# Windowed attention as an unrolled pipeline, with the mask and the maxima as rows of the scores' operands

**Trace summary.** How to read it: one execution, slowest core, us unless ns; L and a number is a source line. 1 busy time by engine, 2 the same in 40 slices (tenths; PEclk the granted TensorE clock), 3 DMA queues, 4 the chain that set the end, 5 groups by cost and what they waited for, 6 DMA issues and landing times. The chain is left out here.

```text
span 2312.3 us, 35473 instructions
## 1 busy us (share of the span) xinstructions
PE 1519.6 (66%) x11691; PEld 1147.4 (50%) x11722; DVE 1324.5 (57%) x3139; ACT 844.9 (37%) x1476; POOL 465.8 (20%) x471
## 2 busy tenths in 40 slices
PE   5996499991388846927885542388829999971062
PEld 2554377771256546815652322287717777761041
DVE  4554455443477637755775775766654666658610
ACT  3552154540156622204664930122204555530020
POOL 0000232210300004740002200177710000000175
PEclk8998699996599957968997565599968999975586
DMA  2000222224132131223220003011130000032054
GB/s 62 14 1 1 52 62 67 61 57 76 41 85 72 36 127 31 53 56 88 74 62 10 1 1 124 4 50 53 51 94 1 0 0 0 1 113 64 10 119 72
DMA packets 164382, 112.39 MB, mean 49 GB/s; under 512 B 19313, under 2 KB 156729, under 8 KB 163346
## 3 DMA queue, kind: packets, MB, share of 16 engines
q1 hardware_dynamic: 145712, 77.12, 13.0%
q0 software_dynamic: 13328, 20.99, 4.1%
q10 hardware_dynamic: 5202, 12.51, 1.8%
HBM read 48.55 MB, written 25.95 MB: 32 GB/s over the span
## 5 line engine op out<-in xcount | busy, mean ns | idle before, releaser
L2376 ACT ACTIVATE bil_pr<-psum,bil_nm 128x256 f32<-128x256 f32 x256 | 107.3, 470 | 133.8 <-DVE bil_nm L2404 133.8
L2404 DVE TENSOR_REDUCE bil_nm<-psum 128x2 f32<-128x512 f32 x128 | 88.2, 689 | 97.3 <-PE psum L2282 97.0
L2282 PE MATMUL psum<-bil_ut,bil_tq 128*128 128x256 f32 x512 | 135.0, 387 | 0.0
L2724 POOL DMA_INDIRECT ec_xg<-ec_tokens,ec_idx_u x32 | 31.6, 986 | 506.4 <-DVE ec_idx_u L2703 496.9
L206 PE MATMUL psum<-tok_feat,tok_w 101*116 101x512 f32 x224 | 105.2, 613 | 21.5 <-DVE tok_feat L329 10.8
L1264 DVE TENSOR_REDUCE l0mha_nm<-psum 128x2 f32<-128x512 f32 x128 | 87.2, 689 | 44.3 <-PE psum L1025 43.9
L808 DVE TENSOR_REDUCE win_nm<-psum 120x8 f32<-120x960 f32 x64 | 72.8, 1158 | 66.3 <-PE psum L536 64.7
L1264 DVE TENSOR_REDUCE l1mha_nm<-psum 128x2 f32<-128x512 f32 x128 | 87.0, 688 | 40.4 <-PE psum L1025 40.2
L2282 PEld LDWEIGHTS psum<-bil_ut,bil_tq 128*128 128x128 f32 x512 | 93.1, 192 | 17.4 <-issue 7.4
L1488 ACT ACTIVATE l2moe_hid<-l2moe_hp 128x512 f32<-128x512 f32 x72 | 45.3, 629 | 151.8 <-DVE l2moe_hp L1727 151.8
L729 POOL TENSOR_TENSOR win_parts<-win_qk,win_zero 128x512 bf16<-128x512 f32 x16 | 16.6, 1038 | 411.0 <-ACT win_qk L662 411.0
(11 more groups left out here) (661 smaller groups left out, 4179.3 us busy)
## 6 DMA issues: line engine op xcount, KB each, us to landing
win_qs<-win_parts SPq DMA_DIRECT2D x96, 64.0 KB
win_ks<-win_parts SPq DMA_DIRECT2D x96, 64.0 KB
l0mha_qs<-l0mha_parts SPq DMA_DIRECT2D x96, 64.0 KB, 2.7
l0mha_ks<-l0mha_parts SPq DMA_DIRECT2D x96, 64.0 KB, 2.6
l1mha_qs<-l1mha_parts SPq DMA_DIRECT2D x96, 64.0 KB, 2.7
l1mha_ks<-l1mha_parts SPq DMA_DIRECT2D x96, 64.0 KB, 2.6
l2moe_got<-l2moe_out SPq DMA_DIRECT2D x8, 512.0 KB, 7.2
ec_wd<-in_ec_down SPq DMA_DIRECT2D x16, 256.0 KB
```

Source lines behind the costliest of these rows:

```text
L2282: mm = pe.matmul(PS[:, h % 4, q * L:(q + 1) * L], tq[p][:, h, q * P:(q + 1) * P], ut[p][:, :], start=True, stop=True)
L2376: i = act.activation(pr[h % 4][:, q, :], PS[:, h % 4, q * L:(q + 1) * L], ACT.Exp, bias=nm[:, h, q:q + 1])
L2404: dve.tensor_reduce(nm[:, h, :], PS[:, h % 4, :].rearrange("q (j c) -> q j c", j=2), AX.X, ALU.max, negate=True).then_inc(s["mx"], 1)
```

**Old kernel.**

| what | value |
|---|---|
| time, median of 3 runs | 2312.83 us (2312.68 to 2320.57) |
| profiled execution, its own time | 2314.81 us |
| its span in the trace | 2312.3 us |
| TensorE busy | 1519.6 us (66%), 11,691 instructions |
| VectorE busy | 1324.5 us (57%) |
| ScalarE busy | 844.9 us (37%) |
| GpSimd busy | 465.8 us (20%) |
| granted clock of TensorE, mean | 0.827 |

**Reference program.**

```python
def _L0_attn_ref(x, ln_g, ln_b, w_in, b_in, w_out, b_out):   # x: 16 x 256 x 128
    starts = np.arange(0, L - 20 + 1, 10)
    idx = starts[:, None] + np.arange(20)
    segs = x[:, idx].reshape(B * S, 20, C)
    normed = _layernorm(segs, ln_g, ln_b)
    segs_out = normed + _mha(normed, w_in, b_in, w_out, b_out)    # 8 heads of 16
    ...                                       # windows added back, divided by their count
h = h + _L0_attn_ref(_layernorm(h, axis=-1), ...)
h = h + _L0_ffn_ref(...)      # attention, then 1 of 8 experts per token
h = h + _L1_attn_ref(...)     # attention over 256 tokens
h = h + _L1_ffn_ref(...)      # ternary weights, 8-bit activations
h = h + _L2_attn_ref(...)     # state space, as a convolution
h = h + _L2_ffn_ref(...)      # 2 of 8 experts per token
h = h + _L3_attn_ref(...)     # bilinear attention
h = h + _L3_ffn_ref(...)      # experts that choose tokens
```

**Change tried.** The windowed attention is written out as 23 steps, in each of which five batches are at different points: batch i + 5 is projected, i + 2 has its row scores, i its column scores, i - 1 its sums, i - 2 its output. The stacks of queries and keys have five buffers and 12 more partitions: six rows of window membership against the mask, and six for the maxima's three bf16 parts of either half of the tiles. The mask differs between the two halves, so keys are held twice, and VectorE copies the second from the first. SyncE's queue moves the maxima into the stack in two transfers per batch. The weights and the constant rows are loaded beside the second normalization, which is unrolled. A copy of the tokens by ScalarE goes, since their buffer is now eight deep.

```diff
-                    def scores(n, row, shift, stationary, moving):
-                        for h in range(2):
-                            bank = 2 * (n % 2) + h
-                            pe.matmul(PS[0:WT, bank, 0:4 * WT], sel[:, row(2 * n + h), :],
-                                      shift[:, :, :].rearrange("p j c -> p (j c)"), start=True, stop=False)
-                            for j in range(4):
-                                o = window_offset(j)
-                                mm = pe.matmul(PS[0:WT, bank, j * WT:(j + 1) * WT],
-                                               stationary[:, 2 * n + h, o:o + WT],
-                                               moving[:, 2 * n + h, o:o + WT], start=False, stop=(j == 3))
+                    def row_scores(b, h):
+                        n = b * NH + h
+                        if h == 0:
+                            pe.wait_ge(s[f"stacks{b % 5}"], (b // 5 + 1) * STACK_DMAS)
+                            pe.wait_ge(s["copied"], b + 1)
+                        if n >= 2:
+                            pe.wait_ge(s["mx"], n - 1)
+                        for j in four:
+                            o = window_offset(j)
+                            mm = pe.matmul(PS[0:WT, h % 2, j * WT:(j + 1) * WT], qs[b % 5][0:MASKED, h, o:o + WT],
+                                           ks[b % 5][j // 2][0:MASKED, h, o:o + WT], start=True, stop=True)
+                        mm.then_inc(s["st_ps"], 1)
+                    def column_scores(b, h):
+                        n = b * NH + h
+                        if h == 0:
+                            pe.wait_ge(s[f"maxed{b % 5}"], (b // 5 + 1) * 32)
...
+                    for i in steps:
+                        for h in range(NH):
+                            if there(i + 2):
+                                row_scores(i + 2, h)
+                            if there(i):
+                                column_scores(i, h)
...
+                    def exponentials(b, h):
+                        act.wait_ge(s["stt_ps"], b * NH + h + 1)
...
+                    def give_maxima(b):
+                        sp.wait_ge(s["mt"], b + 1)
+                        for y in two:
+                            sp.dma_start(qs[b % 5][MASKED + 3 * y:MASKED + 3 * y + 3, :, HOP * y:HOP * y + 2 * WT],
+                                         mt[b % 2][:, 2 * y:2 * y + 2, :]).then_inc(s[f"maxed{b % 5}"], 16)
...
+                    for i in steps:
+                        if there(i + 4):
+                            sp.wait_ge(s["parts"], i + 5)
+                            if there(i - 1):
+                                sp.wait_ge(s["stt_ps"], i * NH)
+                            for g in range(3):
+                                stack(i + 4, g)
+                        if there(i + 1):
+                            give_maxima(i + 1)
+                        if there(i + 4):
+                            for g in range(3, 6):
+                                stack(i + 4, g)
+                        if there(i - 2):
+                            store(i - 2)
...
+                    def copy_keys(b):
+                        dve.wait_ge(s[f"stacks{b % 5}"], (b // 5 + 1) * STACK_DMAS)
+                        if there(b - 5):
+                            dve.wait_ge(s["stt_ps"], (b - 4) * NH)
+                        dve.tensor_copy(ks[b % 5][1][0:STACK, :, :], ks[b % 5][0][0:STACK, :, :])\
+                            .then_inc(s["copied"], 1)
```

Elsewhere, the separate blocks in which GpSimd clears a stage's semaphores (two in the first expert layer, one each in the second, the bilinear attention and the experts that choose) are folded into the block that turns variances into scales. In the expert layers, GpSimd takes a product and, in the second layer, a sum; ScalarE weighs the rows that come back last; and the weights' loads are issued in another order:

```diff
-    ln_scales(nc, t, "bil_ln")
...
-        s.restart(nc)
+        ln_scales(nc, t, "bil_ln", clear=(s,))
...
+                if not first_layer:
+                    pool.tensor_tensor(t.H[:, :, :], t.H[:, :, :], t.U[:, :, :], ALU.add).then_inc(s["summed"], 1)
+                pool.drain()
+                for c in range(CH):
+                    k0, k1 = c * n_, (c + 1) * n_
+                    pool.wait_ge(s["onehots"], c + 1)
+                    pool.tensor_tensor(marks[:, k0:k1, 0, :], at_tile[:, k0:k1, :],
+                                       block_no[:, k0:k1].unsqueeze(2).broadcast_to([P, n_, tiles]), ALU.mult)\
+                        .then_inc(s["blocks"], 1)
...
+                for c in range(CH):
+                    act.wait_ge(s[f"back{c}"], 16 * ntop)
+                    j = ntop - 1
+                    for i in range(c * n, (c + 1) * n):
+                        w = act.activation(got[:, j, i, :], got[:, j, i, :], ACT.Copy, scale=gate[j][:, i:i + 1])
+                    w.then_inc(s["weighed"], 1)
...
-                if not first_layer:
-                    dve.tensor_tensor(t.H[:, :, :], t.H[:, :, :], t.U[:, :, :], ALU.add)
```

More of the change, by code:

```diff
@@ L119, in _ @@
                 def _(pool):
-                    for sem in clear.s.values():
-                        pool.sem_clear(sem)
+                    for sems in clear:
+                        for sem in sems.s.values():
+                            pool.sem_clear(sem)
 def tokenizer(nc, t, a, ctx):
@@ L479, in windowed_attention @@
+            ln_scales(nc, t, "ln_a", clear=(s,))
             w = attention_weights(nc, loop, a, "win")
-            two = range(2)
+            two, four, five = range(2), range(4), range(5)
+            MASKED, ALL = STACK + 2 * WT // WIN, STACK + 2 * WT // WIN + 6
             gb, cover = lb("gb", [P, 2]), lb("cover", [P, 2])
-            us, own = [lb(f"us{i}", [P, 2, D]) for i in two], [lb(f"own{i}", [P, L]) for i in two]
-            ut, qk = [lb(f"ut{i}", [P, L]) for i in two], [lb(f"qk{i}", [P, 2, L]) for i in two]
@@ L487, in windowed_attention @@
+            parts = [lb(f"parts{i}", [P, 3, 2, L], BF16) for i in two]
+            qs = [lb(f"qs{i}", [ALL, NH, L], BF16) for i in five]
+            ks = [[lb(f"ks{i}_{y}", [ALL, NH, L], BF16) for y in two] for i in five]
             v = [lb(f"v{i}", [WT, 4, NH, HS]) for i in two]
+            nm = [lb(f"nm{i}", [WT, 4, NH]) for i in two]
+            nmrest, nms = lb("nmrest", [WT, 4, NH]), lb("nms", [WT, 4, P], BF16)
+            mt = [lb(f"mt{i}", [3 * NH, 4, WT], BF16) for i in two]
+            pt = [lb(f"pt{i}", [WT, NH, 4, WT]) for i in two]
@@ new lines, in windowed_attention, with _ @@
+            with nc.Block() as block:
+                @block.sync
+                def _(sp):
+                    sp.dma_start(masks[STACK:ALL, :, :], a["c_win_rows"]).then_inc(s["masks"], 16)
+                    for dst, src in loads:
+                        sp.dma_start(dst[tuple(slice(None) for _ in dst.shape)], src).then_inc(s["weights"], 16)
+                    sp.wait_ge(s["masks16"], 1)
+                    for k in five:
+                        for n, buf in enumerate((qs[k], ks[k][0], ks[k][1])):
+                            sp.dma_start(buf[STACK:ALL, :, :], masks16[STACK:ALL, n, :].unsqueeze(1)
+                                         .broadcast_to([ALL - STACK, NH, L])).then_inc(s["rows"], 16)
+                @block.scalar
+                def _(act):
+                    act.wait_ge(s["masks"], 16)
+                    act.activation(masks16[STACK:ALL, :, :], masks[STACK:ALL, :, :], ACT.Copy)\
+                       .then_inc(s["masks16"], 1)
+                @block.gpsimd
+                def _(pool):
+                    pool.memset(zero[:, :], 0.0)
+                    pool.memset(nms[:, :, :], 0.0)
+                    for p in two:
+                        pool.memset(v[p][:, :, :, :], 0.0)
+                    pool.drain()
+                    for p in two:
+                        pool.memset(v[p][:, :, :, HD:HD + 1], 1.0)
+                    pool.drain()
+                    pool.nop().then_inc(s["filled"], 1)
+                @block.vector
+                def _(dve):
+                    for k in range(NT // 8):
+                        for i in range(8 * k, 8 * k + 8):
+                            dve.tensor_scalar(t.U[:, i, :], t.H[:, i, :], t.MEAN[:, i:i + 1], t.RSTD[:, i:i + 1],
+                                              ALU.subtract, ALU.mult)
+                        dve.drain()
+                        for i in range(8 * k, 8 * k + 8):
+                            dve.bn_stats(t.BN[:, i, :], t.U[:, i, :])
@@ L504, in _, with transpose_tokens @@
                 def _(pe):
-                    def transpose_tokens(b, p):
+                    def transpose_tokens(b):
                         pe.wait_ge(s["u"], b + 1)
-                        if exists(b - 2):
-                            pe.wait_ge(s["v"], b - 1)
-                        for h in range(2):
-                            mm = pe.transpose(PS[:, 4 + p, h * P:(h + 1) * P], us[p][:, h, :], t.ident[:, :])
+                        if there(b - 1):
+                            pe.wait_ge(s["qk"], b)
+                        for h in two:
+                            mm = pe.transpose(PS[:, 4, h * P:(h + 1) * P], us[b % 2][:, h, :], t.ident[:, :])
@@ L514, in project_queries_keys @@
+                    def project_queries_keys(b):
```

(157 more changed lines are left out.)

337 lines of the change are left out of this document (133 added, 204 removed).

**Predicted.** TensorE set the windowed loop's pace, with SyncE's queue the next limit. Gains of 45 (loop), 8 (prologue) and 12 us (blocks, additions) less 10 (filling) sum to 55 us: 2258 us predicted, range 2236 to 2288.

**Effect.** The edit saved 3.6% of the run time.

| what | before | after |
|---|---|---|
| time, median of 4 runs | 2315.23 us (2312.68 to 2320.57) | 2233.77 us (2228.49 to 2236.51) |
| ratio, 95% interval | | 0.9642 (0.9614 to 0.9671) |
| profiled execution, its own time | 2314.81 us | 2231.07 us |
| its span in the trace | 2312.3 us | 2229.3 us |
| mean granted clock of TensorE | 0.827 | 0.824 |

What follows compares the result with a forecast made beforehand.

Steps and rivals of the forecast that it cites:

- the loop's: Windowed attention's loop: a batch falls from 16.04 to 13.2 us; 16 x 2.8 = 45 us less.
- the expert layers': Expert layers move additions off VectorE; together with five folded semaphore-clearing blocks, allowed 12 us less, priced by no row.
- the selector's products: Windowed loop, TensorE: the product ahead of every head's scores goes; sixteen per batch make 3.4 us.
- next limit: Windowed loop: SyncE's queue, twelve stacks and four stores 11.2 us, with two transfers of maxima 12.4 us per batch.
- the figure forecast for TensorE: Windowed loop: TensorE's share per batch falls to about 15.0 - 3.4 = 11.6 us.
- Prologue and filling: Windowed attention's start: loads beside the second normalization, about 8 us less; deeper pipeline delays first column scores, some 10 back.
- the folded blocks: Five separate blocks that clear semaphores go; unpriced, within the 12 us allowed together with the additions.
- Additions off VectorE: Expert layers: additions move off VectorE, counted as a gain within the 12 us allowed together with the blocks.
- The rival: Windowed loop: SyncE waits in order for maxima without overlap, step 19 us, kernel 2350 us; chance of slower 0.04.

**Why the time came out below the forecast.**

The direction and the main mechanism held; the time lay below the range because two terms were sized too small, the loop's and the expert layers'. A part of the latter had the wrong sign, which took back about 4 us.

- **Main cause, as forecast: the selector's products.** The forecast was that 3.4 us per batch of TensorE's work goes ahead of the scores, and that TensorE had set the pace. Without these products, and nothing else changed, the kernel took 2267.58 us, 46.5 us less than before: more than half of the 81.5 us measured. The rest of the new windowed attention serves to bring the mask and the maxima in without the products; put whole into the kernel before, it gained 49.6 us.
- **The loop: the right limit and step, but for too many batches.** The forecast named the right next limit, SyncE's queue, summed its transfers to 12.4 us, took 13.2 us "with gaps and in-order waits", and multiplied the gain by all 16 batches: 45 us. Where the queue set the pace, the step was indeed 13.2 us (nine turns of the queue with all eighteen transfers of a batch, 118.8 us). There was luck in it: the queue had hardly a gap, and the turns grew because single stacks took 1.0 to 1.7 us to issue instead of 0.60; and in the sum the maxima were too low (1.60 us, not 1.24) and the stores too high (3.07, not 3.73). The step that failed is to count every batch at this pace. The queue had begun to stack 24 us ahead of the first copy of maxima, with five buffers to fill, had no stores at first and stood 2.9 us with nothing to issue (from 295.0), so the first five steps went at TensorE's pace, 11.6 us (TensorE busy 29.18 of 30 us between 300 and 330); the last two, 10.6 us each, had no stacks left to issue. So fifteen steps took 185.6 us, 51.7 us less than before. Their mean of 12.4 us equals the forecast's sum by coincidence. (The step before was 15.94 us from one copy of the maxima to the next; the forecast's 16.04 was one of two alternating distances of stores.)
- **The queue as the limit in the middle of the loop: shown.** With three of a batch's four stores left out of the kernel after, the step fell to 11.6 us there too, the figure forecast for TensorE, which was then busy 29.46 of 30 us; the kernel took 2224.23 us, 9.5 us less. The Trainium skill ("DMA: Bandwidth & Descriptors", section "Issuing engines are not separate DMA queues") calls the time an engine needs to start a DMA usually small relative to the DMA itself. For one stack that holds here (0.60 of 2.5 us to landing); with eighteen transfers in line on one queue, the measurement decides: their issue times set the step in the middle of the loop.
- **Prologue and filling: right within 1 us each.** Forecast were 8 us less and 10 us given back. The first transpose came 7.1 us earlier and the first column scores 3.8 us later, so the filling gave back 10.9. The new windowed attention alone, put into the kernel before, took 2264.48 us, 49.6 us less, where these terms and the loop's made 43 (45 - 10 + 8).
- **The expert layers: the second term, and the step that failed most.** The forecast was "no row prices these, I allow 12 us together", for the folded blocks and the additions. Outside of the windowed attention 32 us were gained. Most of it is a part of the change that the forecast never counted: ScalarE used to issue the experts' weights ahead of the small constants, and TensorE waited for the last of these; now the constants go first and TensorE doesn't wait. With this order, and without TensorE's wait, the kernel that was otherwise as before took 2291.6 us, 22.5 us less, by its trace 10.4 in either expert layer. The trace of before could have priced it: TensorE's first transpose in the first expert layer stood idle until a constant landed that took 12.7 us. With the weights issued behind it, the same constant took 2.2.
- **Additions off VectorE: the wrong sign.** They were counted as a gain. GpSimd takes 8.79 us for the sum that VectorE does in 4.43, and VectorE stands meanwhile: one normalization of 0.33 us took 9.60 beside it. Beside GpSimd's product, a comparison on VectorE took 3.06 us instead of 1.35. The Trainium skill ("SBUF — State Buffer", section "Who interferes with whom") says that VectorE's second pair of ports is GpSimd's only one, held exclusively, and that an operation that needs it waits for the whole of the other's instruction; the trace agrees, with 9.60 us beside 8.79. With sum and product back on VectorE and all else as after, the second expert layer came to its first gather 8.5 us sooner and then took 4.3 us longer for its gathers. The whole kernel took 2228.96 us, and the kernel after beside it 2233.25, which the runs' scatter does not separate.
- **The rival did not occur.** A step of 19 us would have needed SyncE to stand waiting for the maxima and hold up the stacks behind them. In the nine full turns its queue had one gap of over 0.2 us, of 0.37; TensorE waited for the maxima's landing, five times between 300 and 420 us, 6.6 us together.

What remains is about 9 us (81.5 - 49.6 - 22.5), or about 13 with the 4 us that the moved sum and product cost. Its cause stays open. The traces point at two places, which were not run alone: folded semaphore blocks (from the variance's first step to the first normalized row of the first expert layer 3.75 us, before 6.75) and the second expert layer's end, where ScalarE took half of the weighing of the returned rows (21.0 us, before 24.7, to the next stage's scales).

**What to carry to other kernels.**

Once a product is taken off the engine that sets the pace, sum the issue times of the next queue, and count only those batches at this step for which the queue carries its whole load: here five steps at the start took 11.6 us and two at the end 10.6, where a full turn of the queue took 13.2. A mean over all steps that equals the sum does not show that each step follows it. Read every hunk of a diff for the order of loads, and look in the trace for the compute engine's wait on a small constant that is queued behind large weights. Work moved to GpSimd is priced by how long VectorE stands beside it (9.60 us here for a sum that took VectorE 4.43), not by VectorE's own saved time alone.

**What the runs showed that was not expected.**

- A small constant took 12.7 us to land in the first expert layer behind weights that another engine had issued 2.8 us earlier, and 2.2 us ahead of them (12.5 and 2.1 in the second).
- An indirect gather took 4.75 us to issue beside VectorE's 4.43-us sum, against a median of 0.97. It is so in the kernel before too; with the sum on GpSimd none in this layer took over 1.14 us. So VectorE holds up GpSimd as well as the other way round.
- In the middle of the new loop, seven of 108 stack transfers held SyncE's queue for 1.0 to 1.7 us instead of 0.60. Within 0.3 us of the start of each, the trace has a 16-KB transfer of the queue that it lists as "q8 instruction", and another stands at the only gap; five more in this stretch fall beside stores and lengthen nothing. From 325 to 465 us, in the hardware loop of the kernel before, there is one such transfer and no such stack. Whether the one causes the other was not tried.
- The four stores of a batch took 3.07 us in the queue where they took 3.73 in the hardware loop of before, with the same bytes. In before's batches behind that loop, which are written out, they took 3.07 to 3.15. The difference lies in the 0.20 us between one store and the next in the hardware loop.
